# Expert products of the last MLP of a transformer block: two products in a bank of their own beside the last attention scores, products in halves, biases with a semaphore of their own

## What was changed

Banks: the tile stages, which used banks 4, 5 and 7, now use 4 and 5 alone, and bank 7 belongs to the first two products (`BESIDE = 2`) of query tile 0. These may be placed in the order before the last scores; the other 14 still wait for the last exponential and go round banks 0 to 3. Products: each is placed in the order as two halves of three matmuls, one for each half of the contracted rows. Biases have a list and a semaphore of their own, and maskT has four buffers in place of two, so ScalarE's copy of it waits for no product. The sums of the products may be placed among the last scores too.

```diff
--- before.py
+++ after.py
@@ -86,8 +86,21 @@
 
 TILE_STAGES = (("t_turn", 1.0, 0.2), ("t_heads", 0.9, 0.2), ("t_proj", 1.0, 0.8), ("t_norm", 2.8, 0.0), ("t_rows", 0.8, 0.2),
                ("t_logits", 0.9, 0.4), ("t_back", 1.0, 0.1), ("t_gate", 0.8, 0.0), ("t_mask", 1.5, 0.1))
-TILE_BANKS = {"t_turn": 4, "t_heads": 5, "t_proj": 7, "t_rows": 5, "t_logits": 7, "t_back": 4, "t_mask": 4}
+TILE_BANKS = {"t_turn": 4, "t_heads": 5, "t_proj": 4, "t_rows": 5, "t_logits": 4, "t_back": 5, "t_mask": 4}
 BIAS_BANK = 6
+BESIDE = 2
+BESIDE_BANK = 7
+
+
+def chunk_bank(q):
+    return BESIDE_BANK if q < BESIDE else (q - BESIDE) % RING_OWN
+
+
+def chunk_before(q):
+
+    if q < BESIDE:
+        return q - 1
+    return q - RING_OWN if q >= BESIDE + RING_OWN else -1
 
 
 def block_steps():
@@ -263,14 +276,48 @@
         clock["pe"] += cost
         return True
 
+    products = [("chunk", a, c, k) for a in range(QT) for c in range(CHUNKS) for k in range(KT)]
+    biases = [("bias", a) for a in range(QT)]
+    sums = [("combine", a, c) for a in range(QT) for c in range(CHUNKS + 1)]
+    summed = 0.0
+
+    def done(step, time):
+        return step in begun and begun[step] + time <= clock["pe"]
+
+    def emit(steps, cost):
+        begun[steps[0]] = clock["pe"]
+        clock["pe"] += cost
+        order.append(steps.pop(0))
+
+    def experts(ended):
+
+        nonlocal summed
+        if sums:
+            _, a, c = sums[0]
+            made = ("chunk", a, c, KT - 1) if c < CHUNKS else ("bias", a)
+            if done(made, 0.8) and done(("t_gate", a), 1.2) and summed <= clock["pe"]:
+                summed = clock["pe"] + 0.9
+                emit(sums, 0.0)
+                return True
+        if products and (ended or CHUNKS * products[0][1] + products[0][2] < BESIDE):
+            _, a, c, k = products[0]
+            q = chunk_before(CHUNKS * a + c)
+            if done(("t_rows", a), 1.2) and (q < 0 or done(("combine", *divmod(q, CHUNKS)), 0.9)):
+                emit(products, 0.72)
+                return True
+        if ended and biases and done(("t_mask", biases[0][1]), 0.5) and (not biases[0][1] or done(("combine", biases[0][1] - 1, CHUNKS), 0.9)) and ("chunk", biases[0][1], CHUNKS - 1, KT - 1) in begun:
+            emit(biases, 0.4)
+            return True
+        return False
+
     def fill(cost):
         clock["pe"] += cost
         while later and clock["dve"] < clock["pe"] + 0.8:
             take()
         if turns and clock["pe"] > turns[0][0]:
             order.append(turns.pop(0)[1])
-        if not later:
-            stage()
+        if not later and not stage():
+            experts(False)
 
     def values(g, u):
         for n, (_, _, _, w) in enumerate(pieces(UNITS[g][u])):
@@ -308,29 +355,8 @@
     for g, u in waiting:
         values(g, u)
 
-    products = [(name, a, c) for a in range(QT) for c in range(CHUNKS + 1) for name in ("chunk",)]
-    sums = [("combine", a, c) for a, c in [p[1:] for p in products]]
-    summed = 0.0
-
-    def done(step, time):
-        return step in begun and begun[step] + time <= clock["pe"]
-
-    def emit(steps, cost):
-        begun[steps[0]] = clock["pe"]
-        clock["pe"] += cost
-        order.append(steps.pop(0))
-
-    while products or sums or tiles:
-        if stage():
-            continue
-        if sums and done(("chunk", *sums[0][1:]), 1.5) and done(("t_gate", sums[0][1]), 1.2) and summed <= clock["pe"]:
-            summed = clock["pe"] + 0.9
-            emit(sums, 0.0)
-        elif products and products[0][2] < CHUNKS and len(sums) - len(products) <= RING_OWN and done(("t_rows", products[0][1]), 1.2):
-            emit(products, 1.3)
-        elif products and products[0][2] == CHUNKS and done(("t_mask", products[0][1]), 0.5):
-            emit(products, 0.4)
-        else:
+    while products or biases or sums or tiles:
+        if not stage() and not experts(True):
             clock["pe"] += 0.05
 
     slot, filled, used = 0, {}, {}
@@ -397,7 +423,7 @@
         expo = sb("expo", [P, NT, NE])
         esum = sb("esum", [P, NT])
         half_mask = sb("half_mask", [P, TPB, NE])
-        maskT = sb("maskT", [NE, 2, P])
+        maskT = sb("maskT", [NE, QT, P])
         count_i = sb("count_i", [1, 1], I32)
         warm = sb("warm", [P, 1])
         mask_q = sb("mask_q", [P, BLK])
@@ -523,7 +549,7 @@
                    "var", "rstd", "xn", "turned", "high", "low", "at_token", "at_own", "even", "chunk", "sum", "x2", "stats2", "mean2", "var2",
                    "rstd2", "xn2", "change", "change_h", "change_l", "share", "share_h", "share_l", "spread", "applied", "own", "owned")
         ff = semaphores("ff", EXPERTS)
-        fe = semaphores("fe", ("mask", "high", "low", "chunk", "mask_turned", "maskT", "y"))
+        fe = semaphores("fe", ("mask", "high", "low", "chunk", "bias", "mask_turned", "maskT", "y"))
         p_expert = sem("p_expert")
         p_sel = sem("p_sel")
         p_rank = sem("p_rank")
@@ -931,8 +957,7 @@
                 elif e[0] == "t_mask":
                     a = e[1]
                     act.wait_ge(fe["mask_turned"], a + 1)
-                    after(act, fe["chunk"], (CHUNKS + 1) * (a - 1))
-                    act.copy(maskT[:, a % 2, :], psum[0:NE, e[2], 0:P]).then_inc(fe["maskT"], 1)
+                    act.copy(maskT[:, a, :], psum[0:NE, e[2], 0:P]).then_inc(fe["maskT"], 1)
 
         @block.tensor
         def _(pe):
@@ -1248,25 +1273,27 @@
                     pe.wait_ge(fe["mask"], a + 1)
                     bank_read(last_step)
                     pe.transpose(psum[0:NE, bank, 0:P], half_mask[:, a, :], ident[:, :]).then_inc(fe["mask_turned"], 1)
-                elif e[0] == "chunk" and e[2] < CHUNKS:
-                    _, a, c = e
+                elif e[0] == "chunk":
+                    _, a, c, k = e
                     q = CHUNKS * a + c
+                    last_q = chunk_before(q)
                     pe.wait_ge(fe["low"], a + 1)
-                    if q == 0:
+                    if k == 0 and q == BESIDE:
                         pe.wait_ge(c_exp, count_scores(G - 1, len(UNITS[G - 1]) - 1, PAIRS - 1))
-                    if q >= RING_OWN:
-                        pe.wait_ge(fe["y"], Y * ((q - RING_OWN) // CHUNKS) + 2 * ((q - RING_OWN) % CHUNKS) + 2)
-                    for n, (k, x, w) in enumerate((k, x, w) for k in range(KT) for x, w in ((0, 0), (0, 1), (1, 0))):
-                        last = pe.matmul(psum[:, q % RING_OWN, :], (xh_e, xl_e)[x][:, k, a * P:(a + 1) * P],
-                                         wet_r[:, w, k, c * BLK:(c + 1) * BLK], start=(n == 0), stop=(n == 3 * KT - 1))
-                    last.then_inc(fe["chunk"], 1)
-                elif e[0] == "chunk":
+                    if k == 0 and last_q >= 0:
+                        pe.wait_ge(fe["y"], Y * (last_q // CHUNKS) + 2 * (last_q % CHUNKS) + 2)
+                    for n, (x, w) in enumerate(((0, 0), (0, 1), (1, 0))):
+                        last = pe.matmul(psum[:, chunk_bank(q), :], (xh_e, xl_e)[x][:, k, a * P:(a + 1) * P],
+                                         wet_r[:, w, k, c * BLK:(c + 1) * BLK], start=(k == 0 and n == 0), stop=(k == KT - 1 and n == 2))
+                    if k == KT - 1:
+                        last.then_inc(fe["chunk"], 1)
+                elif e[0] == "bias":
 
                     a = e[1]
                     pe.wait_ge(fe["maskT"], a + 1)
                     pe.wait_ge(c_osb, G - 1 + QT)
                     after(pe, fe["y"], Y * a)
-                    pe.matmul(psum[:, BIAS_BANK, 0:E], maskT[:, a % 2, :], be_s[:, :], start=True, stop=True).then_inc(fe["chunk"], 1)
+                    pe.matmul(psum[:, BIAS_BANK, 0:E], maskT[:, a, :], be_s[:, :], start=True, stop=True).then_inc(fe["bias"], 1)
 
         @block.vector
         def _(dve):
@@ -1293,7 +1320,7 @@
             def combine_chunk(f, u, c, bank, mask, x, odd):
 
 
-                dve.wait_ge(f["chunk"], (CHUNKS + 1) * u + c + 1)
+                dve.wait_ge(f["chunk"], CHUNKS * u + c + 1)
                 for i, to in enumerate((x, odd)):
                     of, half = psum[:, bank, i * E:(i + 1) * E], mask[:, 2 * c + i:2 * c + i + 1]
                     if c == 0 and i == 1:
@@ -1307,7 +1334,7 @@
             def combine_bias(f, u, bias, x, odd):
                 dve.wait_ge(f["y"], Y * u + NE)
                 dve.tensor_tensor(x, x, odd, ALU.add).then_inc(f["y"], 1)
-                dve.wait_ge(f["chunk"], (CHUNKS + 1) * (u + 1))
+                dve.wait_ge(f["bias"], u + 1)
                 dve.wait_ge(f["y"], Y * u + NE + 1)
                 dve.tensor_tensor(x, bias, x, ALU.add).then_inc(f["y"], 1)
 
@@ -1595,7 +1622,7 @@
                 elif e[0] == "combine" and e[2] < CHUNKS:
                     _, a, c = e
                     dve.wait_ge(fe["mask"], a + 1)
-                    combine_chunk(fe, a, c, (CHUNKS * a + c) % RING_OWN, half_mask[:, a, :], x_own[:, a, :], xn_e[:, a, :])
```

(1 more changed line is left out.)

## The computation

```python
x = x + 0.5 * ffn(layernorm(x)); x = x + attn(layernorm(x)); x = x + 0.5 * ffn(layernorm(x))
def ffn(x, Wr, br, We, be):            # 8 experts, C = 256
    gates = softmax(einsum('btc,ec->bte', x, Wr) + br)
    mask = (gates > 0.5)
    h = einsum('btc,edc->bted', x, We) + be
    return einsum('bted,bte->btd', h, mask)
def attn(x, ...):                      # q, k of 16 heads of 16, from low rank and rope parts, through gelu
    scores = einsum('bhqd,bhkd->bhqk', q, k) * scale, masked causally
    out = einsum('bhqk,bhkd->bhqd', softmax(scores), v)
    return out @ wo + bo
```

## Where the time went without the edit

| | |
|---|---|
| time, median of 3 runs | 294.89 us (293.24 to 295.16) |
| time of the profiled execution | 295.19 us |
| span of the slowest core (1) in the profile | 293.1 us; the cores 289.1 to 293.1 us |
| PE busy | 255.8 us, 87% of the span |
| DVE busy | 195.1 us, 67% |
| ACT busy | 142.7 us, 49% |
| POOL busy | 51.8 us, 18% |
| PE's share of the chain that ended last | 72% |
| line 1260, the expert products, PE busy | 25.2 us in 96 matmuls |

### Profiler output for the unedited kernel

One profiled execution on the slowest core, in us unless ns is written; L12 is line 12 of the kernel. 1 busy time (PEld: TensorE's weight loads), 2 busy tenths in 40 slices (PEclk: granted clock), 3 DMA queues, 4 the chain that ended last, 5 costly groups with the idle time before them and its releaser, 6 DMA issues.

```text
span 293.1 us, 4914 instructions; the slowest of 8 cores (289.1 to 293.1 us)
## 1 busy us (share of the span) xinstructions
PE 255.8 (87%) x1733; PEld 146.9 (50%) x1733; DVE 195.1 (67%) x514; ACT 142.7 (49%) x230; POOL 51.8 (18%) x99
## 2 busy tenths in 40 slices
PE   0395659877899999998999999999999999989995
PEld 0273337655245554554644445445545445656673
DVE  2746878855436666769979999999991002346874
ACT  2363510020478665767645456554659887522100
POOL 2550471422453405030000000000000001111000
PEclk9998557979999999999579999999999999999999
DMA  5499800000122000000000000000000000000010
GB/s 152 143 254 198 240 19 0 2 2 6 58 86 67 7 0 0 0 3 2 1 0 2 2 2 3 0 3 3 0 2 3 2 3 0 2 0 2 18 35 19
DMA packets 7593, 9.85 MB, mean 34 GB/s; under 512 B 1445, under 2 KB 5678, under 8 KB 7566
## 3 DMA queue, kind: packets, MB, share of 16 engines
q1 hardware_dynamic: 7470, 9.24, 11.5%
q0 software_dynamic: 96, 0.26, 0.4%
HBM read 8.91 MB, written 0.52 MB: 32 GB/s over the span
## 4 chain that ended last, share of the span: by engine, by line
PE 72%; DVE 14%; issue 6%; DMA 4%; ACT 3%; POOL 1%; SPq 1%; DVEq 0%; ACTq 0%
PE psum L1083 13%; PE psum L1191 11%; PE psum L1260 8%; PE psum L1169 7%; PE psum L1133 7%; PE psum L1105 3%; PE psum L1112 3%; DMA xs<-x_dram 3%; PE psum L1030 3%; PE psum L1123 3%; PE psum L1037 3%; DVE pmax L1497 2%; PE psum L1117 2%; DVE wet_r L1339 2%; DVE unread_max L1500 2%
## 5 line engine op out<-in xcount | busy, mean ns | idle before, releaser
L899 ACT ACTIVATE prob<-psum 128x1024 f32<-128x1024 f32 (+15 forms) x86 | 69.2, 846 | 43.6 <-PE psum L1179 42.9
L1497 DVE TENSOR_REDUCE pmax<-psum 128x1 f32<-128x512 f32 x96 | 61.0, 684 | 7.7 <-PE psum L1083 7.3
L1083 PE MATMUL psum<-ks,qs 64*128 64x512 f32 x160 | 60.0, 509 | 3.1 <-DVE pmax L1500 1.4
L1500 DVE CUSTOM_DVE_ANT_0 unread_max<-psum,mask_q 128x512 f32<-128x512 f32 x64 | 41.5, 686 | 8.1 <-PE psum L1083 7.8
L1169 PE MATMUL psum<-qs,ks 64*128 64x32 f32 (+15 forms) x256 | 43.3, 350 | 1.4 <-ACT prob L899 0.8
L1083 PEld LDWEIGHTS psum<-ks,qs 64*128 64x128 f32 x160 | 24.7, 195 | 34.3 <-issue 32.5
L1191 PE MATMUL psum<-prob,vg 128*17 128x512 f32 (+15 forms) x512 | 41.5, 405 | 0.0
L1169 PEld LDWEIGHTS psum<-qs,ks 64*128 64x128 f32 x256 | 27.2, 197 | 13.0 <-ACT prob L899 6.6
L1260 PE MATMUL psum<-wet_r,ks 128*128 128x512 f32 x96 | 25.2, 408 | 0.0
L1133 PE MATMUL psum<-part,select 128*128 128x512 f32 x80 | 24.3, 428 | 0.0
L886 ACT ACTIVATE ks<-psum,ones_row 128x512 fp32r<-128x512 f32 x32 | 20.1, 685 | 6.2 <-PE psum L1133 6.2
(11 more groups left out here) (179 smaller groups left out, 347.7 us busy)
## 6 DMA issues: line engine op xcount, KB each, us to landing
trig<-trig_dram SPq DMA_DIRECT2D x5, 512.0 KB
xs<-x_dram SPq DMA_DIRECT2D x4, 512.0 KB, 8.3
wet_s<-wet_dram SPq DMA_DIRECT2D x4, 512.0 KB, 9.9
x_own<-x_dram SPq DMA_DIRECT2D x4, 128.0 KB
out<-x_own SPq DMA_DIRECT2D x4, 128.0 KB, 1.7
wr_s<-wr_dram SPq DMA_DIRECT2D x1, 256.0 KB
mask_q<-mask_q_dram SPq DMA_DIRECT2D x1, 256.0 KB
wo_s<-wo_dram SPq DMA_DIRECT2D x1, 256.0 KB
```

The source lines that it names most:

```text
L899: act.activation(prob[:, n % NPB, 2 * p:2 * p + 2, c0:Q], psum[:, 2 * p:2 * p + 2, c0:Q], ACT.Exp, scale=SCALE).then_inc(c_exp, 1)
L1083: pe.matmul(psum[:, slot.bank, :], qs[rows, ga, a * P:(a + 1) * P], ks[rows, ga, c * BLK:(c + 1) * BLK], start=True, stop=True).then_inc(c ...
L1497: dve.reduce_max(best, psum[:, slot.bank, :], AX_X).then_inc(c_read, 1)
L1500: dve.tensor_tensor_reduce(out=unread_max[:, slot.n % 2, :], in0=psum[:, slot.bank, :], in1=mask_q[:, :], scale=1.0, scalar=LOWEST, op0=AL ...
```

## Forecast, written ahead of the run

The prediction took TensorE to bound the kernel where the change acts, so only idle time could be gained: 294.9 - 0.9 (half the waits) + 0.3 (banks, second product, switches) = 294.3 us, range 292.0 to 296.6 us in 8 cases of 10.

## Measured

Change in run time: +1.2%.

The changed kernel took 297.88 us (median of 6 runs, 296.16 to 299.38) against 294.44 us for the kernel before; the ratio is 1.0121 with a 95% interval from 1.0086 to 1.0157. It is about 3.4 us slower. The forecast was 294.3 us, with 292.0 to 296.6 us as its range and most of the chance on a time within 1%. Executions in which the cores of a die ran at a lower granted clock and some per cent longer enter no ratio in this document.

What follows compares the result with a forecast made beforehand.

Steps and rivals of the forecast that it cites:

- TensorE bounds the stretch: During the last scores: TensorE busy 5.00 of 5 us, then 4.70 of 5 us, at the full granted clock.
- moving a product into it only shifts work: Last scores: two products make the last exponentials about 3 us later, the work behind 3 us shorter; on TensorE these cancel.
- Two products leave the stretch behind the scores: Behind the last scores: two products, about 3.0 us, leave for the stretch of the last scores, with at most 0.3 us idle.
- The gain of 0.9 us: Behind the last scores: half of TensorE's four waits (0.6 + 0.6 + 0.4 + 0.3 = 1.9 us) goes, 0.9 us.
- The price of 0.3 us: Tile stages on two banks, second product needing the first's sum and tile 0's mask, more matmul switches: 0.3 us lost.
- The counter-scenario: Second product waits ahead of last scores, shared banks delay stages: 3.8 us added, nothing won, 298.7 us; over 1% slower: 0.09.

## Looking back

### Why the prediction was wrong

The main cause of the 3.40 us by which the last stage grew (from the first turning transpose of tile 0 to VectorE's last sum, 50.91 to 54.31 us) is that the new order and the shared banks put waits for VectorE and ScalarE in front of TensorE, the limiting engine, while the products beside the scores gave nothing back for it. TensorE's idle time in the stage rose by 2.0 us (1.9 to 3.9 us); the other 1.4 us is more busy time for the same matmuls (47.0 to 48.4 us). Added one after the other, the parts of the change make the stage longer like this (mean of the cores with full clock):

| kernel | last stage, us | step, us |
|---|---|---|
| before | 50.91 | |
| tile stages on banks 4 and 5 alone | 52.05 | +1.14 |
| and product 1 among the last scores, product 2 in its own bank | 52.76 | +0.71 |
| and the products in halves | 53.03 | +0.27 |
| and the biases free to come late (the changed kernel) | 54.31 | +1.28 |

The third row also brings the new rules for placing sums and biases and the four buffers for maskT. The two largest steps are the late biases and the shared banks. The sizes depend on the order in which the parts are added, since each part also makes the scheduling program place its neighbours differently: with halves and late biases already in and nothing beside the scores, the banks cost 1.74 us, and the products beside then brought 0.28 us.

- That TensorE bounds the stretch, and that moving a product into it only shifts work, was right. Before the last exponential TensorE idled for only 0.26 of 14.92 us. One whole product placed there, on top of the shared banks, made that part 1.61 us longer.
- "Two products leave the stretch behind the scores" was wrong. Only one came to stand before the last scores are done; the second waits for the sum of the first, and that for the mask, and its first matmuls begin 0.33 us before the last exponential ends, when TensorE has no more scores to make. The 2.7 us by which that exponential was delayed are 1.61 us for the product, 0.74 us for the shared banks and about 0.4 us for the rest.
- The gain of 0.9 us, half of TensorE's 1.9 us of waits, is a step that failed. With the banks shared and one whole product moved, all four waits of before were still there (three for the reader of an earlier stage in the same bank, one for the mask itself), and between the turning transpose of tile 3 and the projection of tile 2, which share a bank and had the moved product between them, a wait of 0.14 us became one of 0.6 us. In the changed kernel, with halves and late biases too, the four are gone, but eight others stand in their place, 3.8 us in all: two of the old ones with their stages in turned order (heads behind rows, projection behind logits), the rest new. Moving a product away from stages that depend on each other uncovers what it had covered.
- The price of 0.3 us for shared banks, the second product's wait and more switches was the other step that failed, and by more. The shared banks alone cost 1.14 us: 0.67 us of idle time in three new waits, and 0.47 us of busy time, which stands at the three matmuls right behind these waits, as they no longer overlap the matmul ahead. The products in halves cost another 0.4 us of busy time when they are the main difference to the kernel before (51.29 us for the stage). A count of waits alone would have missed both. The second product itself waited for nothing.
- The list of biases was put at nothing, and it is worth 1.28 us. In the changed kernel all products of tile 1 are placed ahead of the bias of tile 0. The biases of tiles 0 and 1 then meet in one bank, and TensorE goes through bias, VectorE's sum, bias: 2.01 us from the first bias to the next product, of which about 0.8 us is the way to VectorE and back. Most of the rest is a wait of 0.28 us before the rows of tile 3, with 0.19 us of overlap lost behind it. With each tile's bias placed ahead of the next tile's products both waits were gone, and the stage took 53.03 us.
- The counter-scenario had half of the mechanism. It let the second product wait ahead of the last scores, which did not happen, and the shared banks make stages wait for each other, which did. It added 3.8 us of waits to the 1.9 us; the runs show 2.0 us more, and 1.4 us of busy time that it did not name. Its 298.7 us is 0.8 us over the measured time; that it comes so close is partly luck.

The page "PSUM — Partial Sum Buffer" of the Trainium skill, section "PSUM bank collisions raise a hardware error", gives the rule to guard "by **bank × quadrant** (by bank is the simple version), not by address". The kernels follow the simple version, and the traces show its price, mostly 0.3 to 0.8 us of idle TensorE where a stage waits for a bank not yet read; no run here shows a collision.

### What to carry to other kernels

In a stretch where one engine is full, moving work into it gains only the idle time that it fills elsewhere; list those waits, look up what ends each, and ask of each piece that is moved which wait it was hiding. A bank taken away from a chain of short stages costs as soon as two neighbours in the list share one: at each place up to the whole way through the reader and back (0.6 us here), and some overlap between the matmuls around the wait (0.04 to 0.24 us here). When a greedy order gets a second list, look at where the items of the lower list end up: a tiny product that comes late made the full engine wait out a round trip that it would have hidden 24 matmuls earlier.

### What the runs showed of the hardware

In some of the kernels the granted clock fell in the last stage: on four of the eight cores with products in halves as the main difference to the kernel before, on seven with late biases added to that, on one with the two shared banks added as well, and on four with the two shared banks and a whole product among the last scores. In the kernel before, in the changed kernel, with the shared banks alone, and in the changed kernel with each bias placed ahead of the next tile's products it stayed up on all. With products in halves, here is a stretch on core 4, whose clock fell, and then the same place of the list on core 0, whose last stage began 3.78 us earlier and whose clock did not fall:

```profile
253.00:258.00 5.00, 4.18 (x27) 3.04 (x28) 0.57 (x3) 1.70 (x6) 0.00 (x0) 0.56 0.00 0
258.00:260.00 2.00, 2.00 (x6) 1.33 (x4) 0.61 (x3) 0.00 (x0) 0.00 (x0) 0.50 0.00 0
```

```profile
249.22:254.22 5.00, 3.75 (x32) 2.60 (x32) 1.58 (x6) 1.71 (x6) 0.00 (x0) 1.00 0.00 0
254.22:256.22 2.00, 1.82 (x11) 1.16 (x11) 1.42 (x5) 0.73 (x2) 0.74 (x2) 1.00 0.00 0
```

The list of instructions is the same, and still one core drops to 0.50, the lower level of 1.2 GHz, and its stage takes 54.06 us against 51.26 us. In the kernel with halves, late biases and three banks for the tile stages, core 1, the clock fell right behind a thin stretch in which TensorE waited for VectorE around the two biases:

```profile
274.00:275.00 1.00, 0.65 (x3) 0.25 (x2) 0.31 (x1) 0.00 (x0) 0.00 (x0) 1.00 0.00 0
275.00:276.00 1.00, 0.67 (x2) 0.29 (x2) 1.00 (x4) 0.00 (x0) 0.00 (x0) 1.00 0.01 5
276.00:277.00 1.00, 0.96 (x3) 0.80 (x4) 1.00 (x4) 0.00 (x0) 0.00 (x0) 0.56 0.37 126
```

With such a fall the stage is 1.3 to 2.9 us longer (4.4 us on the one core whose clock fell twice), as much as the steps that were to be measured. It comes and goes between cores with the same program, so the steps above were read at full clock alone. What decides whether it comes stays open. The Trainium skill's page "TensorE: Matmul & The Clock Gate", section "What's actually happening", says that the gate knows only a half and a full state; the stretches that lie wholly inside a fall show 0.50, which agrees.
